# A six-layer graph kernel: VectorE's chains cut into separate steps, small columns on GpSimd, another order of the steps

**Profiler page.** How to read it: one execution, slowest core, us unless ns; L and a number is a source line. 1 busy time by engine, 2 the same in 40 slices (tenths; PEclk the granted TensorE clock), 3 DMA queues, 4 the chain that set the end, 5 groups by cost and what they waited for, 6 DMA issues and landing times. The chain is left out here.

```text
span 2827.8 us, 85379 instructions
## 1 busy us (share of the span) xinstructions
PE 2684.8 (95%) x32384; PEld 2018.8 (71%) x32384; DVE 2458.8 (87%) x6758; ACT 1940.5 (69%) x6754; POOL 1410.7 (50%) x2331
## 2 busy tenths in 40 slices
PE   5789999999999999999999999999999999999996
PEld 4567777777777777777777777777777777777764
DVE  7878888889888888889889889888899889888885
ACT  7557676676677776676676776776776676766653
POOL 1745554554544554554554544554555544544553
PEclk9999999999999999999999999999999999999998
DMA  7322332233232332332233332333233233332320
GB/s 204 103 50 54 58 66 56 57 65 60 52 65 55 58 65 56 56 66 58 55 65 61 55 61 60 59 60 58 57 63 65 49 62 62 57 58 54 56 40 23
DMA packets 546322, 175.69 MB, mean 62 GB/s; under 512 B 513664, under 2 KB 545664, under 8 KB 545664
## 3 DMA queue, kind: packets, MB, share of 16 engines
q1 hardware_dynamic: 536704, 157.64, 30.2%
q10 hardware_dynamic: 9216, 12.59, 1.3%
HBM read 31.72 MB, written 12.58 MB: 16 GB/s over the span
## 5 line engine op out<-in xcount | busy, mean ns | idle before, releaser
L991 PE MATMUL bank<-w_hi,ht 128*128 128x384 f16 x3840 | 1041.9, 327 | 0.3 <-DVE t L920 0.3
L991 PE MATMUL bank<-ht,w_hi 128*128 128x128 f16 x9216 | 823.7, 220 | 41.7 <-DMA ht<-qk 34.0
L991 PEld LDWEIGHTS bank<-ht,w_hi 128*128 128x128 f16 x9216 | 722.7, 98 | 117.0 <-issue 66.9
L991 PE MATMUL bank<-ht,w_lo 128*128 128x128 f16 x4608 | 800.1, 220 | 0.0
L991 PE MATMUL bank<-w_lo,ht 128*128 128x384 f16 x1920 | 627.5, 327 | 0.0
L729 ACT ACTIVATE t<-t,few 128x128 f32<-128x128 f32 x1536 | 595.9, 398 | 7.7 <-POOL qk L602 1.9
L991 PEld LDWEIGHTS bank<-w_hi,ht 128*128 128x128 f16 x3840 | 379.4, 99 | 229.8 <-issue 3.5
L991 PEld LDWEIGHTS bank<-ht,w_lo 128*128 128x128 f16 x4608 | 453.7, 98 | 0.0
L588 POOL TENSOR_TENSOR h<-h,row 128x384 f32<-128x384 f32 x256 | 258.2, 1009 | 173.7 <-DVE h L970 173.6
L593 POOL TENSOR_TENSOR few<-few,powers 128x1 f32<-128x1 f32 x256 | 141.5, 553 | 380.8 <-DVE few L828 380.5
L720 ACT ACTIVATE qk<-bank 128x256 f16<-128x256 f32 x576 | 210.1, 377 | 167.5 <-PE bank L991 167.4
(11 more groups left out here) (123 smaller groups left out, 5398.8 us busy)
## 6 DMA issues: line engine op xcount, KB each, us to landing
x<-in_x_dram SPq DMA_DIRECT2D x64, 192.0 KB, 2.3
out_dram<-h ACTq DMA_DIRECT2D x64, 192.0 KB, 1.9
ht<-qk SPq DMA_TRANSPOSE x384, 2.8
w_hi<-in_weights_dram SPq DMA_DIRECT2D x9, 576.0 KB, 5.0
w_lo<-in_weights_dram SPq DMA_DIRECT2D x8, 576.0 KB, 5.3
adj<-in_adj_dram SPq DMA_DIRECT2D x64, 64.0 KB, 2.2
row<-in_rows_dram SPq DMA_DIRECT2D x1, 1920.0 KB, 9.7
row<-in_rows_dram SPq DMA_DIRECT2D x1, 1536.0 KB, 10.9
```

Source lines behind the costliest of these rows:

```text
L991: m = nc.tensor.matmul(out, a, b, start=(first and n == 0), stop=(last and n == 3 * len(left) - 1))
```

**Timings so far.**

| | before |
|---|---|
| time, median of three executions | 2837.66 us |
| span of the profiled execution, first to last instruction | 2827.8 us |
| TensorE busy | 2684.8 us, 95% |
| TensorE weight loads busy | 2018.8 us, 71% |
| VectorE busy | 2458.8 us, 87% |
| ScalarE busy | 1940.5 us, 69% |
| GpSimd busy | 1410.7 us, 50% |
| instructions | 85,379 |

**Task.**

```python
h = relu(layernorm(x))
# GAT, 12 heads of 32
s = q @ k.T / sqrt(32) + beta * adj;  s = where(adj > 0, s, -9e15)
x = x + softmax(s) @ v

h = relu(layernorm(x))
for l in range(2):                          # directed layers DIR_A, DIR_B
    u = (h @ m_left.T) * triu(adj) + (h @ m_right.T) * triu(adj, 1).T
    e = exp(u / sqrt(384)) * adj
    ctx = (e / (sum(e) + 1e-10)) @ (h @ W_lin.T + b)
    h = relu((ctx - mean) / (std + 1e-3) * a + b)
x = x + h

h = relu(layernorm(x))
for l in range(2):                          # DiGCN layers DIG_A, DIG_B
    a = softmax(h @ h.T / sqrt(384)) * adj
    a = a / (sum(a) + 1e-10)
    ctx = (a * upper) @ hl + diag(a) * hs + (a * lower) @ hr
    h = relu(layernorm(ctx) * g + beta)
x = x + h

h = relu(layernorm(x))                      # GRAPHORMER, 12 heads
s = q @ k.T / sqrt(384) + adj;  s = -inf in a row that is all 0
x = x + softmax(s) @ v @ Wo.T + bo
```

**Change tried.** Each chain of VectorE inside a step becomes a row of steps of its own, each with a turn of its own in the strings, so that VectorE can do parts of other streams between two of its links. The wait that `hand_over` made behind each link now stands ahead of the next link. The variance plus epsilon, the negated mean times the root (the shift), and the weights' negated column means go from VectorE to GpSimd; in the DiGCN layers the negated maximum becomes a GpSimd column too, and ScalarE's exp reads the bank with it as its bias, where VectorE subtracted the maximum into a tile ahead of exp. The banks of the directed layers' `gram` and of `back` are given back at VectorE's first product, and the DiGCN layers' `gram` bank at exp. Every string of turns is new. The matmuls and their operands are the same.

```diff
     for layer in range(6):
         if layer not in (DIR_B, DIG_B):
             for g in range(G):
                 add("stats", layer, g)
+                add("gather", layer, g)
...
             add("gram", layer)
+            add("merge", layer)
             add("soft", layer)
+            add("invert", layer)
+            add("weigh", layer)
             add("aturn", layer)
...
 OPENING = {
     "tensor":
-        "320140000011132231213242443403011000002200411113001000223112020222111313133010210000222220200000"
-        "1111113000110110110000002",
+        "342010001001221121332230043443400010100202411113130001010200222211112132300100003122232200020020"
+        "1113111000101011110000020",
...
 RELEASE = {"load": "evicted", "proj": "low", "vals": "evicted", "scores": "scored",
            "flip": "evicted", "mix": "high", "scale": "evicted", "aturn": "evicted",
-           "back": "x_added", "project": "x_added", "gram": "gram"}
+           "back": "handed", "project": "x_added"}
...
+    if name == "gram":
+        return "handed" if layer in (DIR_A, DIR_B) else "exped", step, 0
...
                 for k, w in enumerate(CENTRED_W):
+                    pool.wait_ge(w_sums, k + 1)
+                    nc.gpsimd.tensor_scalar(means[:, 8 + k * C:8 + (k + 1) * C], means[:, 8 + k * C:8 + (k + 1) * C], -1.0 / D, 0.0,
+                                            ALU.mult, ALU.add).then_inc(w_means, 1)
...
-                elif name == "stats":
-
-                    wait_for(pool, r, s, "handed", step, 2)
+                elif name == "gather":
+
+                    wait_for(pool, r, s, "handed", step)
+                    nc.gpsimd.tensor_scalar(VE[s][:, i:i + 1], MV[s][:, i, 1:2], 1.0, 1e-5, ALU.mult,
+                                            ALU.add).then_inc(done[s]["root"], 1)
+                    wait_for(pool, r, s, "root", step, 0)
                     nc.gpsimd.tensor_tensor(RS[s][:, i:i + 1], VE[s][:, i:i + 1], powers[:, 0, 0:1],
                                             ALU.pow).then_inc(done[s]["root"], 1)
+                    wait_for(pool, r, s, "root", step, 1)
+                    nc.gpsimd.tensor_scalar(NM[s][:, i:i + 1], MV[s][:, i, 0:1], RS[s][:, i:i + 1], -1.0, ALU.mult,
+                                            ALU.mult).then_inc(done[s]["root"], 1)
+                elif name == "gram":
+
+                    wait_for(pool, r, s, "handed", step)
+                    nc.gpsimd.tensor_scalar(NM[s][:, 0:1], SE[s], -1.0 / D ** 0.5, 0.0, ALU.mult,
+                                            ALU.add).then_inc(done[s]["root"], 1)
...
                     else:
-                        nc.scalar.activation(E[s], src, ACT.Exp, scale=1.0 / D ** 0.5,
+                        wait_for(act, r, s, "root", step)
+                        nc.scalar.activation(E[s][:, 0], bank_of(r, s, step)[:, 0:P], ACT.Exp, bias=NM[s][:, 0:1], scale=1.0 / D ** 0.5,
                                              accum_out=SS[s][:, 0:1]).then_inc(done[s]["exped"], 1)
...
-            def hand_over(instruction, r, s, step, n):
-
-                instruction.then_inc(done[s]["handed"], 1)
-                wait_for(v, r, s, "handed", step, n)
-
...
-                    hand_over(nc.vector.bn_stats(ST[s][:, i], X[s][:, i]), r, s, step, 0)
-                    hand_over(nc.vector.bn_aggr(MV[s][:, i], ST[s][:, i]), r, s, step, 1)
-                    nc.vector.tensor_scalar(VE[s][:, i:i + 1], MV[s][:, i, 1:2], 1e-5, None,
-                                            ALU.add).then_inc(done[s]["handed"], 1)
-                elif name == "norm":
-
-                    wait_for(v, r, s, "root", ("stats", layer, i))
-                    nc.vector.tensor_scalar(NM[s][:, i:i + 1], RS[s][:, i:i + 1], MV[s][:, i, 0:1], -1.0, ALU.mult,
-                                            ALU.mult).then_inc(done[s]["shift"], 1)
+                    nc.vector.bn_stats(ST[s][:, i], X[s][:, i]).then_inc(done[s]["handed"], 1)
+                elif name == "gather":
+                    wait_for(v, r, s, "handed", ("stats", layer, i))
+                    nc.vector.bn_aggr(MV[s][:, i], ST[s][:, i]).then_inc(done[s]["handed"], 1)
...
-                        hand_over(nc.vector.tensor_reduce(SE[s], u, AX_X, ALU.max), r, s, step, 0)
-                        nc.vector.tensor_tensor(UW2[s], u, SE[s].unsqueeze(2).broadcast_to((P, G, P)),
-                                                ALU.subtract).then_inc(done[s]["gram"], 1)
+                        nc.vector.tensor_reduce(SE[s], u, AX_X, ALU.max).then_inc(done[s]["handed"], 1)
```

More of the change, by code:

```diff
@@ L51, in stream_steps @@
     add("load")
+    add("edge")
     for layer in range(6):
@@ L79, in stream_steps @@
                     add("flip", layer, (0, c))
+                add("absent", layer, 0)
+                add("least", layer, 0)
+                add("inverse", layer, 0)
                 add("scale", layer, 0)
             add("mix", layer, 0)
-            add("back" if layer == GAT else "project", layer, 0)
+            if layer == GAT:
+                add("back", layer, 0)
+                add("add_back", layer, 0)
+            else:
+                add("mix_low", layer, 0)
+                add("project", layer, 0)
         elif layer in (DIR_A, DIR_B):
@@ L93, in stream_steps @@
             add("soft", layer)
+            add("total", layer)
+            add("invert", layer)
+            add("weigh", layer)
+            add("own", layer)
             for g in range(G):
@@ L143 @@
+        "144001330011042202234133104122400032301303304033134134210011244112120331344034120224134303114124"
+        "11044124404203121222002314243324040130213310442402202320210233010104022343311334230",
     "pool":
-        "003232201143323232214114343312204434343320220404423310040404431331010034421101010042442121140032"
-        "212121103",
+        "200323221321432323212143014343323042344343302422040443314010404044130331012040410210101002414421"
+        "2113024013212121103",
     "sync":
-        "20103444243121400030423201114103431222021404233313",
+        "20103444241321400030243201114103431222024104233313",
@@ L155 @@
+        "22223231102021101001333330232321112221333331323221212213333331122212233333322233322333233333",
     "vector":
[L156 to L159, removed]
@@ L160 @@
-        "3323",
+        "203230300222212240131423214421143133203424344332322221420110213023332414123422214444342131313133"
+        "003422314203320324324242124400244340300233333324201144413234300203332004202044340441441203143304"
+        "143341030302030010014113323244444414304043002113401444113133131040000002231044104202041440113240"
+        "212212441101030040430201301110012224002022212401131113412131200031010122200323232221133001111003"
+        "121120221031323111333330212223221221312212313323333312222321223332122312232121333333323313213221"
@@ L161 @@
+        "2333233333232333333222323323323333233333",
     "scalar":
[L162 to L165, removed]
+        "041302011342440330132013413124431023140114213430442234101431202214003112341244240243422242302011"
@@ L166 @@
+        "434000202034311042203113302413242003003103230341301343214100123311442013312240421343030141142414"
+        "103212140434301124222432020123321003010212202302021023310000132323331123311321233323313321121133"
+        "121324203312123232332222133223332233333332333",
     "pool":
-        "003230221134233232421114343321204434433032242004423310040404341331010044120110100224213110023212"
-        "21131032322113332322233323233313323",
+        "200323221123423332221341143413324203043442332342040044303410400443413031103004201241011002012241"
@@ L169 @@
+        "1102013212211132330222132133232232333323123333323",
     "sync":
-        "20103444243121400030423201114130432122021023331321323233",
+        "20103444243121400030243201114130431222021023331321323233",
 }
@@ L185, in signals_of @@
     if name == "stats":
-        return ["handed"] * 3 + ["root"]
+        return ["handed"]
+    if name == "gather":
+        return ["handed"] + ["root"] * 3
     if name == "norm":
-        return ["shift", "centred"]
+        return ["centred"]
     if name == "turn":
@@ L204, in signals_of @@
         return ["scored", "exped"]
+    if name in ("absent", "least", "inverse"):
+        return ["handed"]
     if name == "scale":
-        return ["handed"] * 3 + ["recip", "evicted"]
+        return ["recip", "evicted"]
     if name == "mix":
-        return ["mixed", "low", "high"] if layer == GRAPHORMER else ["recip", "high"]
+        return ["mixed", "high"] if layer == GRAPHORMER else ["recip", "high"]
+    if name == "mix_low":
+        return ["low"]
     if name == "back":
-        return ["handed", "x_added"]
+        return ["handed"]
+    if name == "add_back":
+        return ["x_added"]
     if name == "project":
@@ L213, in signals_of @@
     if name == "gram":
-        return ["handed", "gram", "exped"]
-    if name == "soft":
```

(71 more changed lines are left out.)

79 lines of the change are left out of this document (36 added, 43 removed).

**Outcome.** Slower: a run takes 4.6% more time than it did.

The kernel after the change took 2971.11 us (2963.5 to 2974.4, four runs), the kernel before 2837.73 us beside it: a ratio of 1.046 with a 95% interval of 1.0441 to 1.0479. The profiled execution took 2963.51 us, of which 2961.5 us are the span.

What follows compares the result with a forecast made beforehand. TensorE was taken as the bound, so only its idle time could shrink: 7 us in the opening, 6 in the middle and 2 in the closing make 15 us off 2837.7, or 2822 us, with a range of 2794 to 2842 us.

Steps and rivals of the forecast that it cites:

- GpSimd, busy half of the time, takes on the columns without becoming a limit: On GpSimd: busy half of the time, it takes the moved columns without becoming a limit; each lengthens its chain by a hop.
- a hop in their own chain: On GpSimd: each moved column lengthens its own chain by one hop; no size in us was given.
- taking 130 us of instructions off VectorE: On VectorE: three groups leave, 53.0 + 39.3 + 37.3 = 130 us; most of this was held to be worth nothing.
- 7 us in the opening: First 210 us: VectorE, the fullest engine, loses about 9 us of work; some 7 of TensorE's 61 us idle go.
- 6 in the middle: From 210 to 2680 us: the freer VectorE and the new order take back 6 of TensorE's 52 us idle.
- 2 at the end: Last 148 us: 2 of TensorE's 31 us idle time go.
- TensorE's matmuls stay as they are: Whole kernel: about 2685 us of TensorE's work stays, and only its idle time can go.
- A way to the other side: Cut chains and new order add a 2 us TensorE wait per repeat, GpSimd hops eat opening's gain: 2855 us; slower 0.15.

**Why the prediction was wrong.**

The forecast was 2822 us, a gain of 15 us; the kernel took 2971 us, a loss of 133 us.

The main cause is GpSimd. It has two new small columns of each layer norm (the variance plus epsilon, and the shift) in its fixed queue, and the new order sets its long additions of bias rows beside VectorE's two-source instructions. With the columns left out and the additions replaced by shorter one-source passes over the same elements, the changed kernel took 2825.7 us, and the kernel before with the same passes 2825.8 us: the whole loss is gone. Of the 145 us between 2971.1 and 2825.7 us, replacing the additions alone took away 108 us (to 2863.6 us), and leaving out the columns alone took away 46 us (to 2924.6 us).

The step that failed: "GpSimd, busy half of the time, takes on the columns without becoming a limit". The prediction put their cost at nothing but a hop in their own chain. A busy share of 50% says nothing of an engine whose queue is in a fixed order. The variance and shift columns alone, in the old order, made the kernel 104 us slower (2937.9 us, ratio 1.0365). Two columns of the same form that nobody waited for, put behind each root of the kernel before, cost 86 us (2923.1 us). So most of it was not the hop in the columns' own chain, which the prediction had named, but the parts of other streams behind them: in one place of the trace the bias addition behind a root began 2.22 us after that root's start in place of 1.39 us.

A second step failed with it: that taking 130 us of instructions off VectorE leaves VectorE that much freer. The sum of 130 us was right, but VectorE's busy time fell by 15 us (2458.8 to 2443.7 us). Its two-source instructions that read tiles on chip waited out GpSimd's additions: the addition of the two gram halves went from 302 to 484 ns, a low half of 128x512 elements from 685 to 913 ns, and what stayed on VectorE was busy for 115 us more. The prediction took each duration as fixed. The Trainium skill, Perfetto Trace Analysis, section "Optimizing Scalar/DVE Operations", warns that moving operations between these two engines might not help, because they share a port of the tile memory. This case agrees: of 130 us taken off VectorE, 15 us were left as less busy time.

The forecast gains of 7 us in the opening, 6 in the middle and 2 at the end did not come. TensorE's idle time went from 61 to 64 us, from 52 to 158 us and from 31 to 32 us. That TensorE's matmuls stay as they are was right (its busy time rose by 23 us all the same); that it went on being the bound was not.

A way to the other side was named, but mis-sized: TensorE meeting one unready operand of 2 us more in each of the eleven repeats, 2855 us in all. It was 106 us of idle time in the middle, 9.6 us a repeat. It was also laid to VectorE's cut chains. With the chains joined again, the links one behind the other, the changed kernel took 3034.6 us; so in this order cutting them helps.

What stays open is how the 108 us of the additions divide. The passes took 577 ns where an addition took 1079 ns, so they relieved GpSimd's queue and VectorE at the same time. With each addition cut into three of a third each, what VectorE's instructions took above their undisturbed length fell from 81 to 26 us along a chain of waits over 1800 us (the trace followed back from each instruction to what it waited for last), but GpSimd's work grew by 214 us, and the kernel became 14 us slower. With all columns back on VectorE the new order took 2987.9 us, and VectorE then had 45% of the chain of waits: giving GpSimd less to do is no cure when VectorE gets it. Three parts of the change had no run of their own: the banks given back earlier, the negated maximum as a column of GpSimd, and the new order with the columns on VectorE and the shorter passes on GpSimd.

**What to carry to other kernels.**

Where every engine works through a fixed order, its busy share does not tell whether it has room: look at what stands behind the place where work is to be added, and at how long that part already waits for its own input. Before small work is moved to GpSimd, add the same work there with nobody waiting for it and time that; here this one run gave 86 of the 104 us. And a new order has to be judged by the pairs that it lays side by side: VectorE's reductions and reads of a bank beside GpSimd's long additions were not held up, its two-source instructions on tiles took up to four times as long. A sum of what lies above a group's shortest durations shows this only while some of the group are undisturbed; compare the mean of each group with the kernel before as well.

**What the runs showed of the hardware.**

- A GpSimd column of 128x1 is recorded with 190 to 620 ns where VectorE took 154 and 207 ns, and 0.1 us or so lies between dependent ones; two of them and their gaps moved the next addition by 0.8 us, and by 1.1 us if the 0.3 us is counted for which it had waited for its input before.
- GpSimd's 128x1 power of 0.55 us was never seen to hold up VectorE: none of 169 overlaps with the weighing in the kernel before, none of 43 with a product of two tiles in the kernel after. Its 128x384 addition of 1.0 us held up nearly every two-source instruction on tiles that began under it, even one of 128x12 elements (177 to 681 ns). So the recorded length of a GpSimd instruction does not tell how long it holds VectorE up.
- A one-tile, one-scalar product of VectorE (128x128, both in tiles), as the changed kernel has it for the weighing, was held up too: 20 of 20 under the last bias addition of a graph, 19 of 25 under the addition to `v`. Maxima and reads of a bank were not.
- A 128x128 addition on GpSimd takes half as long as a 128x384 one (490 to 518 against 1018 to 1079 ns) and not a third, so cutting it up costs.
